# Bias columns and zero products in the last turns of a selective scan, rank products and idle products in its head

## The diff under test

- The bias blocks move from turns 24 to 27 to turns 24, 26, 28 and 30. Turns 24, 26 and 28 have no sums; turn 30 sums one group of two pairs, and the bias columns stand behind it.
- The bias turns before the 30th get 3 zero products behind the bias columns. Turns 25 and 27, now without bias columns, get 3. Turn 28 has 3 where it had 6. Odd turns with `bc_mm` or `dts` (3, 5, 11, 13 and 21) have 3 where they had 2.
- The rank products take all 128 rows: VectorE first fills both rank tiles with zeros (128x1024, its first instruction), and SyncE waits for that (`rank_padded`) before it loads the 16 rows of each. Sums and shapes of the results stay as they are.
- Two idle products in place of one stand behind the rank products, and three new ones behind the transposes.

```diff
+BIAS_AT = (24, 26, 28, 30)
...
-        w_xdt = view(28544, DIRS * P)[0:RANK].rearrange("p (k c) -> p k c", k=DIRS)
-        w_dt = view(29056, DIRS * P)[0:RANK].rearrange("p (k c) -> p k c", k=DIRS)
+        w_xdt = view(28544, DIRS * P).rearrange("p (k c) -> p k c", k=DIRS)
+        w_dt = view(29056, DIRS * P).rearrange("p (k c) -> p k c", k=DIRS)
...
-            get("w_xdt", w_xdt, d["w_xdt"])
-            get("w_dt", w_dt, d["w_dt"])
+            sp.wait_ge(rank_padded, 1)
+            get("w_xdt", w_xdt[0:RANK], d["w_xdt"])
+            get("w_dt", w_dt[0:RANK], d["w_dt"])
...
-            keep_warm(1, 6)
+            keep_warm(2, 6)
             got("ident")
             for im in range(IMAGES):
                 turn(0, im)
+            keep_warm(3, 6)
...
-                if 24 <= i < 28:
-                    bias_blocks(i - 24)
-                elif i < PAIRS - 2:
-                    add_zeros(2 if makes_bc or i in DTS_AT else 3 if i % 2 else 6)
+                if i in BIAS_AT:
+                    bias_blocks(BIAS_AT.index(i))
+                if i < PAIRS - 2:
+                    add_zeros(3 if i % 2 or i in BIAS_AT else 2 if makes_bc or i in DTS_AT else 6)
...
+            dve.memset(view(28544, 2 * DIRS * P), 0.0).then_inc(rank_padded, 1)
             dve.wait_ge(load["x"], 16)
```

More of the change, by code:

```diff
@@ L282, in build @@
         var_ready, rstd_ready, ln_ready = sem("var_ready"), sem("rstd_ready"), sem("ln_ready")
-        xt_padded, w_i2_padded = sem("xt_padded"), sem("w_i2_padded")
+        xt_padded, w_i2_padded, rank_padded = sem("xt_padded"), sem("w_i2_padded"), sem("rank_padded")
         xt_ps, resid = [sem("xt_ps_0"), sem("xt_ps_1")], sem("resid")
```

## What the kernel has to compute

```python
xc = silu(conv3x3(layernorm(x) @ in_proj_w[:, :128]) + conv_b)      # 128 channels
x_dbl = einsum("bchw,oc->bohw", xc, xproj_w)                         # ranks, B and C of 4 directions
dts = einsum("kbrl,kdr->kbdl", dt_stack, dt_w)                       # 16 ranks to 128 channels
delta = softplus(dts + dt_b)
def step(h, inp):                                                    # the scan, 256 positions, 16 states
    dt, bt, ct, ut = inp
    h = exp(dt[..., None] * A) * h + (dt * ut)[..., None] * bt[:, None, :]
    return h, einsum("bdn,bn->bd", h, ct)
...
xe = xn[None] * ln_g[:, None] + ln_b[:, None]                        # first expert block, 8 experts
h = gelu(einsum("end,edh->enh", xe, W1) + b1[:, None])
```

## The kernel as it stood

| | us |
|---|---|
| median of 3 runs | 309.79 |
| lowest and highest | 308.72, 310.91 |
| the profiled execution, its own time | 309.88 |
| its span, first to last instruction | 308.0 |

### Its profile

The page is one execution under the profiler, slowest core; times in us unless marked ns, Lnnn a source line. Parts: engine busy times, 40 slices in busy tenths (PEclk is TensorE's granted clock), DMA queues, the critical chain, the costliest instruction groups (busy, mean ns, idle before and its releaser), DMA issues.

```text
span 308.0 us, 4965 instructions
## 1 busy us (share of the span) xinstructions
PE 267.9 (87%) x1719; PEld 136.2 (44%) x1730; DVE 237.0 (77%) x639; ACT 160.9 (52%) x353; POOL 128.9 (42%) x97
## 2 busy tenths in 40 slices
PE   8986869878987886998899889999999997999883
PEld 4332222222222233323455667865556754656551
DVE  2308999999999999797766885655878457898956
ACT  1138748846863353161557388767751556633431
POOL 4000898999999987743500044500001000003002
PEclk9999999999999999599999999999999799999998
DMA  6991000000000000003100000000000000000000
GB/s 180 328 399 65 0 2 1 1 2 0 1 2 0 0 2 0 0 2 128 78 0 2 1 3 0 2 2 1 2 1 0 3 0 2 0 0 3 0 11 9
DMA packets 5290, 9.50 MB, mean 31 GB/s; under 512 B 2721, under 2 KB 3425, under 8 KB 5010
## 3 DMA queue, kind: packets, MB, share of 16 engines
q1 hardware_dynamic: 5266, 9.19, 8.6%
HBM read 9.06 MB, written 0.13 MB: 30 GB/s over the span
## 4 chain that ended last, share of the span: by engine, by line
PE 41%; DVE 30%; POOL 12%; issue 9%; ACT 6%; POOLq 0%; DVEq 0%; ACTq 0%
DVE arena L1547 11%; POOL arena L503 7%; PE ps L1038 6%; PE ps L1053 6%; DVE arena L1538 3%; PE ps L848 3%; DVE x L1663 2%; PE ps L926 2%; PE ps L809 2%; PE ps L1210 2%; DVE arena L1889 2%; PE ps L1068 2%; PE ps L1197 2%; PE ps L815 2%; DVE arena L1663 2%
## 5 line engine op out<-in xcount | busy, mean ns | idle before, releaser
L503 POOL TENSOR_TENSOR arena<-arena 128x1024 f32<-128x1024 f32 x31 | 72.9, 2355 | 11.8 <-DVE arena L1547 9.2
L1547 DVE TENSOR_TENSOR_SCAN arena<-ps,arena 128x1024 f32<-128x1024 f32 x32 | 73.0, 2283 | 0.0
L626 ACT ACTIVATE ps<-ps,aneg 128x510 f32<-128x510 f32 x64 | 39.5, 656 | 47.4 <-PE ps L926 47.4
L448 POOL TENSOR_TENSOR rstd<-ve,mhalf 128x2 f32<-128x2 f32 (+1 forms) x14 | 10.4, 743 | 101.3 <-DVE ve L1419 93.9
L926 PE MATMUL ps<-arena 32*128 32x510 f32 x128 | 37.4, 668 | 15.0 <-DVE arena L1538 12.5
L1538 DVE TENSOR_TENSOR arena<-ps,arena 128x1024 f32<-128x1024 f32 x32 | 38.5, 1205 | 2.8 <-PE ps L932 2.7
L932 PE MATMUL ps<-arena 32*128 32x512 f32 x128 | 37.4, 667 | 0.7 <-DVE arena L1538 0.7
L685 ACT ACTIVATE arena<-ps,cols 128x256 f32<-128x256 f32 x64 | 25.6, 474 | 14.3 <-PE ps L1040 13.8
L970 PE MATMUL ps<-idle 128*128 128x512 bf16 x86 | 23.3, 386 | 1.1 <-issue 0.5
L1663 DVE SCALAR_TENSOR_TENSOR x<-ps,ww,x 128x64 f32<-128x64 f32 x86 | 18.0, 277 | 7.0 <-PE ps L1068 6.9
L926 PEld LDWEIGHTS ps<-arena 32*128 32x128 f32 x128 | 10.1, 190 | 28.6 <-DVE arena L1538 21.6
(11 more groups left out here) (232 smaller groups left out, 545.6 us busy)
## 6 DMA issues: line engine op xcount, KB each, us to landing
arena<-in_w SPq DMA_DIRECT2D x5, 512.0 KB, 5.3
bias<-in_rpb SPq DMA_DIRECT2D x1, 1408.0 KB, 7.4
w<-in_w SPq DMA_DIRECT2D x2, 512.0 KB, 5.6
arena<-in_w SPq DMA_DIRECT2D x1, 1024.0 KB, 11.0
arena<-in_w_conv SPq DMA_DIRECT2D x1, 576.0 KB, 4.0
w_bc<-in_w_bc SPq DMA_DIRECT2D x1, 512.0 KB, 6.2
c<-in_c SPq DMA_DIRECT2D x1, 336.0 KB, 5.6
arena<-in_spread SPq DMA_DIRECT2D x1, 256.0 KB, 6.4
```

Of the source, the lines that this page charges most:

```text
L503: pool.tensor_tensor(hc[:, i % HC_SLOTS], states[i % 4], c_all, ALU.mult).then_inc(hc_done, 1)
L626: act.activation(a, a, ACT.Exp, scale=aneg[:, q:q + 1]).then_inc(exp_done, 1)
L1547: dve.tensor_tensor_scan(h, decay_banks(i).rearrange("p s l -> p (s l)"), h, 0.0, ALU.mult, ALU.add).then_inc(scan_done, 1)
```

## Timing with the edit

Run time went down by 1.3%.

| | before, us | after, us |
|---|---|---|
| median of 4 runs each, side by side | 310.35 | 305.09 |
| lowest and highest | 308.72, 310.99 | 303.74, 306.32 |
| the profiled execution, its own time | 309.88 | 303.91 |
| its span | 308.0 | 302.0 |
| mean granted clock in it | 0.975 | 0.996 |

The ratio of the times is 0.9869, with a 95% interval from 0.9827 to 0.991: 1.3% faster. The forecast was 305.5. The median after lies between two kinds of runs: two took 303.74 and 303.91 us, two 306.26 and 306.32.

The account below looks back on a forecast made before the run. The scan runs at VectorE's pace except where TensorE's clock falls and it comes late; the head is a single chain largely at the lower clock. 309.88 - 2.6 (bias turns) - 1.8 (head) = 305.5 us; range 303.8 to 308.4.

Parts of the forecast that it names:

- The bias turns: Last scan turns: three zeros behind the bias columns keep the clock up, VectorE keeps 3.32 us a turn; gain 2.6 us.
- The head: Start to convolution: 128-row rank products and idle products raise TensorE's clock earlier; gain taken as 1.8 us.
- best case: Head: clock up before the transposes, convolution at 10.47 us in place of 12.61; gain 2.14 us.
- the fill and a late rise: Head: allowance of 0.3 us for VectorE's fill delaying loads and the unknown moment of the clock's rise.
- the rank products: Head: same number of passes on 128 rows taken at no cost, idle products behind them starting at 6.46 us.
- The idle products: Head: two behind the rank products take 0.44 us at full clock; three behind the transposes end by the input product.
- the third case: Head: clock rises as late as before, input product at 9.13 to 9.67, convolution 13.1 to 13.6; loss 0.45 to 1.0 us.
- The rule that spoke against it: Head: warm-up is a budget of TensorE busy time, so filling 16 rows to 128 brings nothing; 307.3 to 308.3 us.
- Rival 1: Head gains nothing because the clock answers to how long the array is occupied; 307.3 to 308.3 us, chance 0.20.
- Rival 2: Bias turns: three zeros are too few, the clock falls once all the same, only the head gains; 308.1 us, chance 0.13.
- Rival 3: Added products run at the lower clock and lie on the path in head and bias turns; 311.7 us, chance 0.05.
- Behind the scan: Low clock of the stretch from 240 us may fall elsewhere or not at all; 1 us to either side.

Follow-up runs that it names:

- experiment 1: Kernel before with the new bias turns and zeros alone, its head the old one; 306.62 us, ratio 0.991.
- experiment 5: Changed kernel without zero products in bias turns 24, 26 and 28, columns staying in the new turns; 308.34 us.
- experiment 6: Changed kernel with bias columns in turns 24 to 27 as before, three zeros in each; 304.3 us, ratio 0.9844 to the kernel before.
- experiment 3: Changed kernel without its four new idle products in the head, rank products still on 128 rows; 304.61 us, ratio 0.9849 to the kernel before.
- experiment 4: Changed kernel with rank products on 16 rows again, no fill, new idle products kept; 306.76 us, ratio 0.9933 to the kernel before.
- experiment 7: Changed kernel with two zeros instead of three in odd turns 3, 5, 11, 13 and 21; 304.78 us.
- experiment 2: Kernel before with the new head alone, bias columns in turns 24 to 27 without zeros; 306.95 us, ratio 0.9927.
- experiment 9: Changed kernel with one zero instead of three in each bias turn; 305.74 us over ten runs, the traced one 613 us.
- experiment 8: Changed kernel unaltered, run again twice; 304.35 us and 305.14 us.

## Review

### Why the prediction was right

**The total: partly luck.** Forecast 305.5, median 305.09. But the terms came to 6.0 us in the trace, and not to 4.4. The median is that near because half of its four runs are the upper ones of 306.3, which the prediction doesn't have. Over all twelve runs of the changed kernel the median is 304.46.

**The bias turns: right, and to a tenth.** The term was 2.6, the trace gives 2.65, and experiment 1 gives 2.65 with the old head. The step that it rested on, that zeros hold the clock and lie beside VectorE's turn, is shown by three runs: without them it falls (5), with them in the old turns it holds (6), and in the changed kernel TensorE idles 0.44 us behind them where 0.37 was worked out. What the prediction left open between the two edits is settled: the zeros do it, not the move. This doesn't hang on single traces: the mean granted clock is 0.985 or more in 42 of the 44 runs with three zeros in each bias turn (the changed kernel and experiments 1, 3, 4, 6 and 7), and in 4 of the 59 with none (the kernel before and experiments 2 and 5). Two of these 4 are runs of the kernel before, 306.47 and 306.51 us at 0.996. That the size came out to a tenth is luck in part, since it was read from the trace against which it is measured: up to scan 30 a fall cost 0.47 in experiment 2 and 0.4 in experiment 5.

**The head: right in mechanism, short in size.** The term was 1.8, the trace gives 2.67, above the best case of 2.14. Of the 0.87 between them, 0.34 had been kept for the fill and a late rise, and neither cost that: the fill held SyncE up by 0.20 us, the upper bound, and the rank products still began at 4.31, before the 4.45 of the kernel before. The other 0.53 lies above the best case. The step that was mis-sized there is the rank products, taken at no change: the two idle products behind them, taken to start at 6.46, started at 6.07, 0.4 of the 0.53. This is hardly the clock. In experiment 3 the rank products end at the lower clock, and the next product still starts at 6.12. Eight passes on all rows start 0.13 us sooner there than eight on 16 rows, and last 0.21 less (4.32 to 6.12; 4.45 to 6.46); why was not tried. Transposes to input product took 1.35 (1.45 worked out) and input product to convolution 2.09 (2.12).

**The idle products: a part with no effect.** The prediction costed them as part of the same step. Experiment 3 shows that the 128 rows carry the whole gain. In experiment 4 the idle products without the rows put the input product where the third case had it (9.41, within 9.13 to 9.67); the convolution lost 0.26 and not 0.45 to 1.0, because the clock rose within the second input product. As the moment of the rise differs between executions, one trace of each would not settle this. But the first input product takes 1.10 us in all eight traces with 128 rows (that of experiment 9, of 613 us, left out), and 1.91 to 2.04 in the three with 16 (before, experiments 1 and 4). And of the runs with a mean granted clock of 0.995 to 0.997, the nine with 16 rows take 306.5 to 306.8 us, the 17 with 128 rows 303.7 to 304.5. Two runs each of experiments 1 and 4, 305.0 to 305.4 at 0.990 or 0.991, lie between. They were not traced, so an earlier rise with 16 rows isn't excluded there.

**The rule that spoke against it.** Experiment 4 keeps TensorE occupied from 1.35 to 9.41 with hardly a gap, 2.07 us of it by 16-row passes, and its clock is still at 1.2 GHz in the input product at 9.41; with the same passes on 128 rows it is at 2.4 GHz by 6.1. By the page "TensorE: Matmul & The Clock Gate" of the Trainium skill (Part 1, What's actually happening) a budget of busy time should have raised it in both. Here the measurement decides: with the passes on 16 rows the clock rose 5 us later or more (within the second input product, from 11.12 on). Rival 1 falls with it.

**Rival 2** did not happen in a trace of the changed kernel, and none of its twelve runs has less than 0.985. **Rival 3** is what experiments 4 and 5 do in one place each: 0.26 us later than before in the head, and bias columns of 1.86 on the path in turn 30.

**Behind the scan** 1 us to either side was allowed. It was a gain of 0.68. Ten traces agree on two values: 171.7 to 171.8 us from scan 30 to the end where the clock holds in the stretch around 240 us (the changed kernel and experiments 1, 3, 4, 6, 7 and both of 8), and 172.4 where it falls there (before, and experiment 2). No instruction of that part is changed but the columns of turn 30. The head doesn't decide it: experiments 1 and 4 hold with 16 rows, experiment 2 falls with 128. It goes with the zeros in the bias turns: the eight traces that hold have them, the two that fall have none, and the trace of experiment 5, also without, falls at 292 us and not around 240. Why a clock that held in the scan should hold 110 us later was not tried by itself.

No version beats the changed kernel clearly. Experiments 3 and 6, each with one edit less, are its equals.

### What to carry to other kernels

Where a clock falls, look for the turn in which wide products were replaced by narrow ones, and put back a few idle ones where the trace shows the engine idle anyway: here they cost nothing while the clock was up (experiments 6 and 7), and lay on the path where it was down (experiment 4). In a cold start, read the clock from the durations of equal shapes, and fill narrow products up to all rows before adding idle ones. Undo such edits one by one: of the parts here, two carried the whole gain.

### What the runs showed of the hardware

- A fall of the clock among the bias columns costs very different amounts: 2.65 us up to scan 30 in the trace of before, 0.47 in that of experiment 2; and in experiment 5 one run in four has none (304.32 at 0.997), as two runs of the kernel before. That the kernel before has times from 305.5 to 311.5 may come from there; no trace of its upper or lower times was taken.
- The granted clock is given as 1.00 in the first 12 us of the trace of before, where equal shapes take twice their later time (2.04 and 1.02 us).
- From a cold start, behind the same seven idle products, the clock rose at different moments: ahead of the rank products at 4.25 us in experiment 2, behind them at 6.12 in experiment 3, and with 16-row rank products only within the second input product, from 11.12 on, in experiment 4.
- A load of 32 KB that lands late moves the whole kernel: 0.5 us for `w_dt` in experiment 8.
